# A causal mask written turned in SBUF, the weights' lower parts last, and new orders on four engines

### What is the reference?

```python
x = x + 0.5 * ffn(layernorm(x))
x = x + attn(layernorm(x))
x = x + 0.5 * ffn(layernorm(x))
...
def ffn(x):   # D 128, 16 experts of hidden size 64, 2 a token, and a shared expert of 128
    scores = softmax(x @ Wg.T)
    wk, idx = top_k(scores, 2)
    cw = sum(one_hot(idx, 16) * wk[..., None], axis=1)
    h = u * silu(g)              # u, g = split(einsum("td,edh->teh", x, W1))
    return einsum("te,teh,ehd->td", cw, h, W2) + (us * silu(gs)) @ Ws2   # us, gs = split(x @ Ws1)
...
def attn(x):  # 16 heads of 8, rotary scaling of q and k
    scores = where(causal, q @ k.T / sqrt(128), -inf)
    return softmax(scores) @ v @ Wo.T + bo
```

### What was edited?

The mask leaves the selectors pack and TensorE. GpSimd clears 32 partitions of mask_t and writes the triangle there, and VectorE copies them to the other three strips. In `up`, the term with the weights' low part comes last, for both chunks of a unit, and only it waits for the low part; the gate itself waits for the high part alone. All other lines are new orders of the same steps on TensorE, GpSimd, ScalarE and VectorE, with other PSUM banks; the attention has ten fill matmuls where it had seven. The lists are shown up to the first feed-forward step's second half; those of the attention and of the last step change in the same way.

```diff
@@ -46,7 +46,7 @@
 UP_LOW_BY_DVE = [0, 2]
 ROUTED_BY_POOL = [1, 2]
 STACKED_BY_DVE = [(1, 1), (1, 3)]
-UP_TERMS = [(0, 0), (1, 0), (0, 1)]
+UP_TERMS = [(0, 0), (0, 1), (1, 0)]
 
...
@@ -63,7 +63,7 @@
 E_WIDTH = [[HALF + P], [2 * HALF, HALF + P]]
 
 PACKS = {"first": (F32, [("wg", NE), ("rank", HT * NE)]),
-         "selectors": (BF16, [("ident_bf", P), ("sel", NPAIR * P), ("mask_bf", P)]),
+         "selectors": (BF16, [("ident_bf", P), ("sel", NPAIR * P)]),
...
@@ -346,18 +346,21 @@
                 last.then_inc(s_cw, 1)
 
             def up(bank, n, u, side):
-                for i, ch in enumerate(UNITS[u]):
-                    for e, (a, b) in enumerate(UP_TERMS):
-                        if u == 0 and side == 1:
-                            pe.wait_ge(*((s_xlo, n + 1) if b else (s_xhi, n + 1)))
+
+                for e, (a, b) in enumerate(UP_TERMS):
+                    if u == 0 and side == 1 and e < 2:
+                        pe.wait_ge(*((s_xlo, n + 1) if b else (s_xhi, n + 1)))
+                    if n == 0 and side == 1 and a == 1:
+                        pe.wait_ge(s_up_lo[u], 1)
+                    for i, ch in enumerate(UNITS[u]):
                         last = mm(bank[:, i * HALF:(i + 1) * HALF], up_parts[a][:, ch, side, :], xf_parts[n][:, b, :],
-                                  start=(e == 0), stop=(e == len(UP_TERMS) - 1))
+                                  start=(e == 0 and i == 0), stop=(e == len(UP_TERMS) - 1), skip_group_check=True)
                 return last
 
             def gate_up(n, u, bank):
                 bank = claim(bank, "gate", n, u)
                 if n == 0:
-                    pe.wait_ge(s_up_lo[u], 1)
+                    pe.wait_ge(s_up_hi, u + 1)
                 up(bank, n, u, 1).then_inc(s_g, 1)
 
             def other_up(n, u, bank):
@@ -407,16 +410,6 @@
                 for i in range(HT):
                     last = mm(bank[:, i * P:(i + 1) * P], xf[2 + h][:, i * P:(i + 1) * P], c["wv"][:], start=True, stop=True)
                 last.then_inc(s_vp, 1)
-
-            def turned_mask(bank):
-
-                bank = claim(bank, "mask")
-                pe.wait_ge(s_sel, 16)
-                for b in range(GH):
-                    for g in range(NGRP):
-                        last = mm(bank[strip(g), b * P:(b + 1) * P], c["mask_bf"][:, b * ROWS:(b + 1) * ROWS], c["ident_bf"],
-                                  start=(b == 0), stop=(b == GH - 1), skip_group_check=True)
-                last.then_inc(s_mask, 1)
 
             def select(h, banks):
...
                     if h == 0 and g == 0:
-                        pe.wait_ge(s_mask_t, 1)
...
@@ -556,184 +549,186 @@
             gate_up(0, 0, bank=0)
             other_up(0, 0, bank=2)
             gate_up(0, 1, bank=3)
-            other_up(0, 1, bank=4)
-            gate_up(0, 2, bank=5)
-            other_up(0, 2, bank=1)
+            other_up(0, 1, bank=0)
+            features(1, bank=3)
+            gate_up(0, 2, bank=4)
+            other_up(0, 2, bank=5)
             gate_up(0, 3, bank=0)
-            turned_mask(bank=2)
-            features(1, bank=5)
-            other_up(0, 3, bank=4)
-            gate_up(0, 4, bank=2)
-            logits(1, bank=0)
-            weights_t(0, bank=6)
-            other_up(0, 4, bank=7)
-            ffn_down(0, 0, bank=3)
+            logits(1, bank=6)
+            other_up(0, 3, bank=7)
+            gate_up(0, 4, bank=1)
+            gate_up(1, 0, bank=2)
+            gate_up(1, 1, bank=3)
+            weights_t(0, bank=4)
+            other_up(0, 4, bank=0)
+            gate_up(1, 2, bank=5)
             spread_weights(0, 1, bank=1)
-            gate_up(1, 0, bank=2)
-            spread_weights(0, 2, bank=6)
-            spread_weights(0, 3, bank=5)
-            gate_up(1, 1, bank=4)
-            gate_up(1, 2, bank=1)
+            spread_weights(0, 2, bank=2)
+            other_up(1, 0, bank=4)
+            ffn_down(0, 0, bank=7)
+            other_up(1, 1, bank=6)
+            spread_weights(0, 3, bank=1)
             ffn_down(0, 1)
-            spread_weights(0, 4, bank=6)
+            spread_weights(0, 4, bank=2)
+            gate_up(1, 3, bank=1)
             ffn_down(0, 2)
-            other_up(1, 0, bank=5)
+            gate_up(1, 4, bank=0)
+            weights_t(1, bank=4)
             ffn_down(0, 3)
-            gate_up(1, 3, bank=0)
+            spread_weights(1, 1, bank=6)
             ffn_down(0, 4)
...
-            keys_in(0, bank=2)
+            features(2, bank=5)
+            other_up(1, 4, bank=1)
+            queries(0, bank=0)
+            keys_in(0, bank=5)
             ffn_down(1, 2)
             ffn_down(1, 3)
             ffn_down(1, 4)
-            select(0, banks=(2, 0, 1, 4))
-            values_in(0, bank=5)
-            fill(2, bank=3)
+            select(0, banks=(5, 0, 1, 2))
+            values_in(0, bank=3)
+            fill(2, bank=4)
             max_scores(0, 0, 0, 0, bank=6)
-            max_scores(0, 0, 1, 0, bank=2)
+            max_scores(0, 0, 1, 0, bank=4)
+            features(3, bank=3)
+            max_scores(0, 1, 0, 0, bank=0)
+            fill(1, bank=6)
+            queries(1, bank=3)
+            max_scores(0, 1, 1, 0, bank=6)
+            fill(1, bank=5)
+            less_maximum(0, 0, bank=4)
+            max_scores(0, 2, 0, 0, bank=0)
+            scores(0, 0, 0, 0, bank=4)
+            keys_in(1, bank=3)
+            max_scores(0, 2, 1, 0, bank=6)
+            scores(0, 0, 0, 1, bank=0)
+            fill(1, bank=5)
+            less_maximum(0, 1, bank=4)
+            values_in(1, bank=5)
+            max_scores(0, 3, 0, 0, bank=2)
+            scores(0, 1, 0, 0, bank=0)
+            max_scores(0, 3, 1, 0, bank=6)
+            fill(1, bank=5)
+            less_maximum(0, 2, bank=4)
+            scores(0, 1, 0, 1, bank=2)
             fill(1, bank=0)
...
@@ -830,6 +825,13 @@
 
                 pool.wait_ge(s_xn, m + 1)
 
+            def mask_rows():
+
+                nc.gpsimd.memset(mask_t[strip(0)], 0.0).then_inc(s_mask_zero, 1)
+                pool.wait_ge(s_mask_zero, 1)
+                nc.gpsimd.affine_select(out=mask_t[strip(0)], in_=mask_t[strip(0)], compare_op=ALU.is_ge, fill=BIG, base=0,
...
@@ -880,56 +882,55 @@
             nc.gpsimd.affine_select(out=ident_f[:], in_=ident_f[:], compare_op=ALU.not_equal, fill=1.0, base=0,
                                     pattern=[[-1, P]], channel_multiplier=1).then_inc(s_ident, 1)
             pool.wait_ge(s_exponent, 1)
+            zero_weights()
+            zero_maxima(1)
             zero_values(0)
-            zero_weights()
+            mask_rows()
+            inverse_root(0)
+            up_low(1)
+            ones_values(0)
+            inverse_root(1)
+            ones_rows()
+            up_low(3)
+            up_low(4)
             clear_selections()
-            ones_values(0)
-            inverse_root(0)
-            ones_rows()
-            ports_free(0)
-            zero_maxima(1)
-            zero_maxima(0)
-            up_low(1)
-            up_low(3)
-            inverse_root(1)
-            ports_free(1)
-            up_low(4)
-            zero_values(1)
             fill_selections()
             weighted(0, 2)
+            route_weights(1)
+            weighted(0, 4)
             head_columns()
-            weighted(0, 4)
-            route_weights(1)
+            zero_maxima(0)
+            weighted(1, 1)
             inverse_root(2)
             ports_free(2)
-            weighted(1, 1)
             weighted(1, 2)
-            bias_out(0)
             weighted(1, 3)
             weighted(1, 4)
             inverse_root(3)
-            ones_values(1)
             maxima_parts(0, 0)
+            zero_values(1)
+            bias_out(0)
             bias_out(1)
             maxima_parts(0, 1)
             keep(0, 0, 0)
+            ones_values(1)
             maxima_parts(0, 2)
...
@@ -991,10 +992,6 @@
                 sc.wait_ge(s_g, k + 1)
                 nc.scalar.activation(act[:, k % ACT_SLOTS, 0:w], bank_of["gate", n, u][:, 0:w], ACT.Silu).then_inc(s_act, 1)
 
-            def mask_copy():
-                sc.wait_ge(s_mask, 1)
-                nc.scalar.copy(mask_t[:].rearrange("p b f -> p (b f)"), bank_of["mask",]).then_inc(s_mask_t, 1)
-
...
@@ -1034,70 +1031,69 @@
             feature_copy(0)
             feature_high(0)
             up_high(1)
-            gate_exp(0)
+            gate(0, 0)
             up_high(2)
+            gate(0, 1)
             up_high(3)
-            gate(0, 0)
-            up_high(4)
-            gate(0, 1)
-            gate(0, 2)
-            mask_copy()
             feature_high(1)
             feature_copy(1)
+            up_high(4)
+            gate_exp(0)
+            gate(0, 2)
             gate(0, 3)
             gate(0, 4)
+            gate(1, 0)
             weights_copy(0)
+            gate_exp(1)
             spread_copy(0, 2)
-            gate_exp(1)
+            gate(1, 1)
```

(205 more changed lines are left out.)

105 lines of the change are left out of this document (13 added, 92 removed).

### Where does the old version spend its time?

How to read it: one execution, slowest core, us unless ns; L and a number is a source line. 1 busy time by engine, 2 the same in 40 slices (tenths; PEclk the granted TensorE clock), 3 DMA queues, 4 the chain that set the end, 5 groups by cost and what they waited for, 6 DMA issues and landing times.

```text
span 108.4 us, 3303 instructions; the slowest of 8 cores (107.3 to 108.4 us)
## 1 busy us (share of the span) xinstructions
PE 100.3 (93%) x1293; PEld 86.0 (79%) x1293; DVE 76.6 (71%) x206; ACT 65.0 (60%) x125; POOL 46.8 (43%) x92
## 2 busy tenths in 40 slices
PE   5988697999999899999999999999989999999991
PEld 5878577999999777767777767865669989999990
DVE  1478199753757779999999989984075568947452
ACT  5053993684491271688775685899948399950200
POOL 6652774388299122346326124147226174440000
PEclk9999999999999999999999999999999999999999
DMA  2899997100000000000000000000000000000101
GB/s 60 159 182 285 344 242 150 48 6 0 0 0 6 0 6 0 6 0 0 6 0 6 0 0 6 0 6 0 0 9 0 0 0 0 6 0 0 48 0 48
DMA packets 2558, 4.42 MB, mean 41 GB/s; under 512 B 368, under 2 KB 1520, under 8 KB 2416
## 3 DMA queue, kind: packets, MB, share of 16 engines
q1 hardware_dynamic: 2400, 4.16, 15.7%
q10 hardware_dynamic: 144, 0.07, 0.2%
HBM read 3.96 MB, written 0.26 MB: 39 GB/s over the span
## 4 chain that ended last, share of the span: by engine, by line
PE 66%; ACT 8%; DVE 8%; DMA 7%; issue 4%; SPq 2%; POOL 2%; DVEq 0%; ACTq 0%; POOLq 0%
PE ps L353 17%; PE ps L381 12%; PE ps L455 7%; DMA probs_b<-in_w_up 7%; PE ps L505 5%; PE ps L486 4%; PE ps L392 4%; ACT probs_b L1017 3%; PE ps L344 3%; PE ps L463 3%; PE ps L515 2%; PE ps L470 2%; PE ps L548 2%; DVE kept L264 2%; PE ps L432 1%
## 5 line engine op out<-in xcount | busy, mean ns | idle before, releaser
L353 PE MATMUL ps<-xf_parts,up_parts 128*128 128x256 f32 x216 | 32.8, 293 | 1.8 <-ACT act L992 1.1
L353 PEld LDWEIGHTS ps<-xf_parts,up_parts 128*128 128x128 f32 x216 | 27.6, 189 | 2.8 <-ACT act L992 1.3
L381 PE MATMUL ps<-c_downs,hid 128*128 128x128 f32 x144 | 18.9, 276 | 0.0
L381 PEld LDWEIGHTS ps<-c_downs,hid 128*128 128x128 f32 x144 | 17.6, 191 | 0.2
L1332 DVE TENSOR_REDUCE neg_max<-ps 128x2 f32<-128x768 f32 (+1 forms) x16 | 16.4, 1082 | 0.5 <-PE ps L463 0.2
L803 POOL TENSOR_TENSOR hid<-product,spread 128x512 f32<-128x512 f32 x10 | 12.7, 1282 | 8.8 <-ACT spread L984 7.1
L1017 ACT ACTIVATE probs_b<-ps 128x1024 f32<-128x1024 f32 (+1 forms) x16 | 14.3, 948 | 3.0 <-PE ps L486 3.0
L992 ACT ACTIVATE act<-ps 128x512 f32<-128x512 f32 (+1 forms) x20 | 10.7, 561 | 5.6 <-PE ps L353 4.6
L1256 DVE TENSOR_TENSOR product<-ps,act 128x512 f32<-128x512 f32 x16 | 10.9, 685 | 3.2 <-PE ps L353 3.0
L455 PE MATMUL ps<-stacked 32*128 32x256 f32 (+1 forms) x96 | 11.3, 311 | 0.0
L455 PEld LDWEIGHTS ps<-stacked 32*128 32x128 f32 x96 | 7.3, 183 | 3.1 <-issue 1.6
(11 more groups left out here) (118 smaller groups left out, 174.1 us busy)
## 6 DMA issues: line engine op xcount, KB each, us to landing
c_rows<-in_rows SPq DMA_DIRECT2D x1, 1026.0 KB, 15.6
probs_b<-in_w_up SPq DMA_DIRECT2D x4, 256.0 KB, 6.3
c_downs<-in_downs SPq DMA_DIRECT2D x1, 576.0 KB, 10.4
c_late<-in_late SPq DMA_DIRECT2D x1, 512.0 KB, 12.8
c_selectors<-in_selectors SPq DMA_DIRECT2D x1, 320.0 KB, 7.8
x_all<-in_x SPq DMA_DIRECT2D x2, 128.0 KB, 3.7
probs_b<-in_w_up SPq DMA_DIRECT2D x1, 128.0 KB, 4.1
out<-x_all SPq DMA_DIRECT2D x1, 128.0 KB, 1.9
```

The source lines that it names most:

```text
L353: last = mm(bank[:, i * HALF:(i + 1) * HALF], up_parts[a][:, ch, side, :], xf_parts[n][:, b, :], start=(e == 0), stop=(e == len(UP_TERMS) ...
L381: last = mm(out_of(n, i), hid[:, k % HID_SLOTS, j * HALF + i * P:j * HALF + (i + 1) * P], c["w_down"][:, UNITS[u][j], :], start=first, sto ...
```

### How fast was the old version?

| what | value |
|---|---|
| time, median of 3 (range) | 111.08 us (110.56 to 111.15) |
| the profiled execution's own time | 110.08 us |
| its span on the slowest core | 108.4 us (cores 107.3 to 108.4) |
| busy: TensorE, VectorE, ScalarE, GpSimd | 93%, 71%, 60%, 43% of the span |
| chain that ended last: TensorE, ScalarE, VectorE, DMA | 66%, 8%, 8%, 7% |
| two fill matmuls on that chain | 0.43 us |
| granted TensorE clock | full in all slices |

### Faster or slower?

Faster: a run takes 0.57% less time than it did.

The changed kernel takes 110.38 us (median of 20; kernel before in the same comparison 110.88 us, also 20). The ratio is 0.9943, 95% interval 0.992 to 0.9966: faster by 0.57%. The profiled execution's slowest core, core 2, has a span of 108.4 us, as before; it ran at about half clock for some 3 us near the start. The next slowest, core 7, kept its clock and has 108.2 us. The stages are read on core 1, whose clock stayed up.

The account below looks back on a forecast made before the run. From about 18 us TensorE was taken as the bound, with time winnable only ahead of it; 1.5 us gained against 0.3 + 0.4 + 0.3 lost, about 0.5 us less, gave 110.5 us, range 109.2 to 112.0.

Parts of the forecast that it names:

- second outcome: Whole kernel: time within 0.5% of the kernel before, chance 0.22, beside faster 0.46 and slower 0.32.
- The wait of 1.07 us for the first gate: TensorE, between 12.1 and 18.5 us: putting the gate's activation ahead of ScalarE's late casts should remove this 1.07 us.
- The mask's matmuls take 0.41 us off TensorE: TensorE ahead of 18.5 us: dropping the turned mask's matmuls gains a further 0.41 us.
- The first units start 0.3 us later: Start of kernel: GpSimd writes the mask ahead of the first inverse root, delaying root and first units some 0.3 us.
- The routing weights come 0.8 us later: VectorE: the router's exponential between gates adds two 1.28 us table loads; weights perhaps 0.8 us later, about 0.4 showing.
- a cover for a loss: TensorE: two second-half gates run while routing weights are late, so about 0.4 us of some 0.8 us shows.
- Three more fills cost 0.3 us: Attention on TensorE: three more fill matmuls cost about 0.3 us where they don't sit in waits.
- The rest of the new orders is worth nothing, within a microsecond: Stages already full: the other new orders only move work, counted as nothing, with an uncertainty of a microsecond.

### Why the prediction came out right, and where its steps did not

The forecast was 110.5 us, with faster as the likeliest of three outcomes (0.46); measured were 110.38 us and a ratio of 0.9943 (0.992 to 0.9966), an interval that reaches into the forecast's second outcome, within 0.5%. The number held, most of the steps did not, and that it held was partly luck. In what follows the front is the stretch from TensorE's first unit to the first matmul of the attention's first select, and the rest is what follows to TensorE's last matmul.

**The main cause of the gain**, as far as moves were undone one by one, is that TensorE has the second half's first two gates to do while VectorE finishes the routing weights of the first half. In the kernel before, TensorE waited 0.62 to 0.77 us for these weights on all eight cores; in the changed kernel one core still waits there, 0.36 us. With the two gates alone put back behind the transposes of those weights, TensorE waits 1.07 us on core 1, the front takes 28.64 us and not 27.80 (medians of the cores), and the kernel takes 110.25 us beside 110.13 for the kernel before (ratio 1.0004): nothing is left of the gain. The gates are so worth 0.8 us. The other 0.6 us of the front's gain (29.23 to 28.64) belongs to the other moves together and was not split further. On core 1 the sum of the front can be followed. Before, TensorE waited there as its timeline shows:

```profile
8.84 3.14 PE L353 MATMUL ps<-xf_parts,up_parts 128*128 128x256 f32 x24 [0.26 <-POOL up_parts L793]
12.71 1.00 PE L353 MATMUL ps<-xf_parts,up_parts 128*128 128x256 f32 x6 [0.74 <-ACT act L992]
14.21 0.44 PE L314 MATMUL ps<-ident_f,xn 128*128 128x128 f32 x2 [0.16 <-ACT act L992]
17.27 0.27 PE L334 MATMUL ps<-c_selectors,cw_parts 128*128 128x128 bf16 x2 [0.71 <-DVE cw_parts L273]
```

These are a low part, the first gate, the second transposes and the routing weights, 1.9 us in all; after the change 0.4 us of waits is left. With the 0.41 us of mask matmuls gone that is 1.9 us, and the front on this core went from 29.64 to 27.80 us.

**What holds the gain down** stands behind the front. With the new front and the old lists from the first select to the end, the kernel takes 108.36 us beside 110.12 (ratio 0.9833). The new lists of the attention and the last step cost 1.1 us there: 69.12 us from select to end, not 68.03.

Step by step:

- *The wait of 1.07 us for the first gate should go because the gate is put ahead of the late casts.* It is gone, but 1.07 us was the longest of four such waits (0.31 us the shortest); the other four cores had none. And the move by itself is no gain: with the first gate alone put ahead of the casts of units 3 and 4 in the kernel before, the kernel got slower (111.27 beside 110.13 us, ratio 1.0065), since the table load then held back the cast of unit 3 and TensorE waited 0.92 to 1.22 us for its low part. The step failed in treating one released wait as a gain without looking at what would end last next. What the gate's place is worth among the other new orders was not tried.
- *The mask's matmuls take 0.41 us off TensorE.* Not by themselves: with the mask alone moved the kernel took 110.04 beside 110.13 us (ratio 0.9984, 0.9955 to 1.0012), and a longer wait for ScalarE right behind the vacated place took up most of it. They can count only where the wait behind them is filled; that this happens in the changed kernel fits the sum on core 1 and was not tried by itself.
- *The first units start 0.3 us later.* They start 0.44 us later, and 0.29 us of it goes when the mask is written late, as forecast. Yet with the mask written late the time stayed (0.9947): the fastest core won about 0.4 us, the slowest 0.1. In the one profile of that kernel the slowest core waited 2.1 us for the second half's x.
- *The routing weights come 0.8 us later, behind two more table loads, and 0.4 us shows.* The exponential did move from 8.20 to 14.00 us on core 1, but the routing weights were ready at 16.46 us, not 17.12 (16.6 and 16.9 us on the median core): VectorE's first step took 0.49 us, not 1.62, which the forecast did not foresee. The two gates were credited as a cover for a loss; they were the larger part of the gain.
- *Three more fills cost 0.3 us.* Taking three away shortened select-to-end by 0.39 us: the kernel took 109.06 us, and with ten fills and the old term order, in the same comparison, 109.44. Nearly the size forecast. The chain of the kernel before held all seven of its fills, 1.8 us, and not only the two of 0.43 us that the table ahead names; that is 0.26 us a fill, where the removal gave back 0.13.
- *The rest of the new orders is worth nothing, within a microsecond.* This is the step that failed most: new lists in full stages cost 0.7 us beyond the fills, 0.4 us from the first select to the second half's turned heads and 0.3 us from there to the end (23.24 beside 22.95 us). In this last stretch it is not waiting that grew: the traces have the same 194 matmuls in it with either list, with 0.04 us of TensorE's waits in the new order and 0.21 in the old. So the order of the same matmuls does change the length of a full stage, which the forecast took for impossible; what in the order does it is not settled.
- Letting the low parts come last, which the forecast did not price, is worth nothing that shows: with the old term order the ratio to the kernel before was 0.9931 (0.9904 to 0.9959).

The forecast also worked with one core. The front took 28.67 to 29.95 us over the cores before, by how late their transfers landed, and 27.68 to 28.28 with the new front and old lists. With the changed kernel in the old term order, whose time ratio is that of the changed kernel, the median core's span fell from 107.8 to 107.4 us and the slowest one's, which is timed, from 108.4 to 107.7.

Ahead of the select the forecast came to a gain of 0.8 us; with the new front and the old lists the kernel gained 1.76 us, 0.37 of it in the rest, so about 1.4 us ahead of the select. For the rest the forecast had a loss of 0.3 us; the profiles show 0.73 (69.13 beside 68.40). A gain that was taken too small and a loss that was taken too small cancelled.

### What carries over to other kernels?

Moving work off a full engine gains only if the wait that follows it does not grow by as much; look at the next wait on the same engine first, and fill it with independent work (here two gates for 0.6 to 0.8 us). When a change replans several stages, measure each stage's new order with the others held: one stage won here and another gave most of it back (ratio 0.9833 with the old lists behind the front, 0.9943 with the new). Where the time is that of the slowest of eight cores, read several cores, the slowest above all: a wait seen on one may be absent on half of the others, and a gain on the others is not timed.

### What did the runs show of the hardware?

**VectorE's short steps beside GpSimd.** In the kernel before, on core 5, the step that takes 0.49 us after the change took 1.63 us, from 14.84 to 16.47 us. GpSimd's timeline of that core:

```profile
14.24 1.27 POOL L793 TENSOR_TENSOR up_parts<-probs_b,up_parts 128x512 fp32r<-128x512 f32 x1 [0.81 <-DVE xn L1187]
15.46 0.98 POOL L837 MEMSET v_aug<- 128x1024 f32 x1
```

The first of VectorE's two instructions of 128 x 16 elements ended as GpSimd's subtraction ended (15.5 us), the second as its memset ended (15.46 + 0.98 = 16.44 us). The step took 1.61 to 1.73 us on every core of the three profiles with this order on GpSimd. After the change the memset stands in the attention, and only short casts of GpSimd run beside the step: 0.49 to 0.56 us on every core of the six profiles with the new order. The Trainium skill's page "SBUF — State Buffer", section "Who interferes with whom", states that VectorE shares a port pair with GpSimd, that certain of its instructions (tensor_scalar among them) can take that pair when their operands meet conditions, and that whichever engine issues first then holds it for its whole instruction. The trace agrees with this: 1.63 us beside long GpSimd instructions, 0.49 us beside short ones. No run moved the memset alone, so for this step it is argued. For another step a run shows it. The changed kernel writes the mask just ahead of the first inverse root, and on core 0 VectorE's one instruction for the variance, issued 0.04 us behind GpSimd's select, lasted until the select ended; with the mask alone written later (last line) it took 0.17 us:

```profile
4.02 0.64 POOL L832 TENSOR_SCALAR_AFFINE_SELECT mask_t<-mask_t 32x512 bf16<-32x512 bf16 x1
4.06 0.63 DVE L1179 TENSOR_SCALAR var<-mv 128x2 f32<-128x2 f32 x1
...
4.07 0.17 DVE L1179 TENSOR_SCALAR var<-mv 128x2 f32<-128x2 f32 x1
```

In the changed kernel it took 0.58 to 0.65 us on the four cores where it was issued behind the select, and 0.17 us on the four where it was issued with the select's start or after its end; with the mask written late it took 0.17 us on all eight.

**A table load.** In the changed kernel it takes 1.28 us; on core 1 the cast ahead of it ended at 7.94 us, 0.02 us before it starts, and the activation behind it starts 0.02 us after its end (7.96 + 1.28 = 9.24, start 9.26). The Trainium skill's page "ScalarE: Activation LUTs", section "What ACT_TABLE_LOAD costs", gives about 1283 ns for the load, which agrees, and about 1380 ns of drain with it, which these rows do not show; here the measurement decides.

**The TensorE clock on one core.** On core 2 of the changed kernel's profile x landed 0.8 us later than on core 0 (first statistics at 3.94 beside 3.14 us), and TensorE stood idle for 1.17 us ahead of its first transposes. The granted clock of that core, windows of 1 us (bounds, length, busy us and instructions of TensorE, its weight loads, VectorE, ScalarE and GpSimd, then the granted clock, DMA share and GB/s):

```profile
8.00:9.00 1.00, 1.00 (x7) 0.88 (x7) 0.56 (x3) 0.98 (x2) 0.64 (x1) 0.67 0.83 249
9.00:10.00 1.00, 1.00 (x7) 1.00 (x6) 0.82 (x7) 0.97 (x2) 0.84 (x3) 0.50 1.08 293
10.00:11.00 1.00, 1.00 (x7) 1.00 (x7) 0.70 (x5) 0.62 (x1) 0.86 (x2) 0.50 1.06 358
11.00:12.00 1.00, 1.00 (x7) 1.00 (x7) 1.00 (x4) 0.56 (x2) 0.00 (x0) 0.62 0.99 329
12.00:13.00 1.00, 1.00 (x11) 1.00 (x11) 0.89 (x2) 0.96 (x4) 0.37 (x1) 1.00 1.01 324
```

0.50 is the lower level, 1.2 GHz. The first 18 matmuls took 3.83 us there and 2.50 us on core 1, and the core's span was 108.4 us where core 1's was 107.4. Core 3 stood idle for 1.17 us at the same place and core 1 for 1.11 us, and both kept the full clock. So neither the late transfer nor this wait is shown to have brought the clock down; the cause stays open.
